# Layer 0: the weighing between the two heads' scores also in the steps with three search tiles

### What does this kernel compute?

```python
xf = (x * cw[:, :, None, None]).reshape(B, C, N).transpose(0, 2, 1)
Q, K, V = (heads_split(xf @ W.T + b) ...)
scores = jnp.einsum('bhnd,bhmd->bhnm', Q, K) / d ** 0.5
bias = (1.0 - mf[:, :, :, None] * mf[:, :, None, :]) * NEG
w = jax.nn.softmax(scores + bias, axis=-1)
attn = jnp.einsum('bhnm,bhmd->bhnd', w, V)
attn = attn.transpose(0, 2, 1, 3).reshape(B, N, C) @ Wo.T + bo
y = _layernorm(xf + attn, gamma, beta)
```

### What does the change do?

In `step` of TensorE the condition that picks the special order of steps with three search tiles is replaced by False, so that they run in the order of all others.

```diff
-                    three = None not in tiles
+                    three = False
                     scores(mb, s, 0)
                     extra(kind, mb, s)
                     if t == NT - 1 and ahead(kind, u):
                         turn_maxima(it + 1)
                     if three:
                         search_at(0)
                     filler(kind, mb, s, 0)
                     if extra_unit(kind, s) == ("sp", 0):
                         spatial(kind, mb)
                     if not three:
                         search_at(0)
...
                         weigh_before()
                         scores(mb, s, 1)
                         search_at(1)
                         filler(kind, mb, s, 1)
                         search_at(2)
                     else:
                         scores(mb, s, 1)
                         search_at(1)
                         weigh_before()
                         search_at(2)
                         filler(kind, mb, s, 1)
```

### Where does the old version spend its time?

How to read it: one execution, slowest core, us unless ns; L and a number is a source line. 1 busy time by engine, 2 the same in 40 slices (tenths; PEclk the granted TensorE clock), 3 DMA queues, 4 the chain that set the end, 5 groups by cost and what they waited for, 6 DMA issues and landing times. The chain is left out here.

```text
span 3821.8 us, 49967 instructions
## 1 busy us (share of the span) xinstructions
PE 3656.2 (96%) x14840; PEld 2130.8 (56%) x14840; DVE 2171.0 (57%) x2762; ACT 1949.0 (51%) x2831; POOL 1853.8 (49%) x1003
## 2 busy tenths in 40 slices
PE   5889999999999999999999778999999999999997
PEld 4556556556566565565565334555555555555554
DVE  5353553644643634635534435686868686868676
ACT  2334444454454454454544535575757575757564
POOL 0566687686786786876877610030303030303030
PEclk8999999999999999999999899999999999999999
DMA  6445445464454456355454132254536363636352
GB/s 216 130 139 150 152 118 153 142 169 134 136 178 130 127 159 178 107 158 156 128 154 109 48 118 73 78 157 136 176 113 193 105 195 102 198 96 201 93 161 88
DMA packets 250136, 530.43 MB, mean 139 GB/s; under 512 B 45265, under 2 KB 51025, under 8 KB 247793
## 3 DMA queue, kind: packets, MB, share of 16 engines
q1 hardware_dynamic: 249840, 526.82, 46.9%
HBM read 326.65 MB, written 115.34 MB: 116 GB/s over the span
## 5 line engine op out<-in xcount | busy, mean ns | idle before, releaser
L1443 POOL TENSOR_TENSOR zacc<-zacc,prob 128x1024 f32<-128x1024 f32 x434 | 1037.8, 2395 | 281.3 <-ACT prob L924 281.3
L924 ACT ACTIVATE prob<-ps_t 128x1024 f32<-128x1024 f32 x512 | 524.8, 1025 | 1015.8 <-PE ps_o L743 504.6
L1255 DVE TENSOR_REDUCE nmax<-ps_s 128x1 f32<-128x1024 f32 x504 | 616.5, 1223 | 721.0 <-PE ps_s L727 719.4
L2023 ACT ACTIVATE prob<-ps_s,nmax 128x1024 f32<-128x1024 f32 x512 | 569.6, 1113 | 502.7 <-DVE nmax L2151 498.2
L2151 DVE TENSOR_REDUCE nmax<-ps_s 128x1 f32<-128x1024 f32 x512 | 602.5, 1218 | 221.4 <-PE ps_s L1840 206.0
L1852 PE MATMUL ps_o<-prob,vs 128*64 128x512 f32 x2048 | 500.3, 609 | 6.0 <-DVE vs L2162 5.1
L743 PE MATMUL ps_o<-prob,vt 128*64 128x512 f32 x2048 | 498.8, 608 | 1.1 <-ACT prob L924 1.1
L707 PE MATMUL ps_t<-qa,ka 128*128 128x512 f32 x1024 | 458.3, 448 | 28.4 <-ACT prob L924 17.7
L708 PE MATMUL ps_t<-qb,kb 70*128 70x512 f32 x1024 | 409.0, 399 | 0.0
L2330 POOL TENSOR_TENSOR al<-stage,ah 128x1024 fp32r<-128x1024 f32 x32 | 76.1, 2379 | 644.1 <-ACT ah L2071 644.1
L727 PE MATMUL ps_s<-ka,qa 128*128 128x512 f32 x1008 | 345.1, 424 | 30.9 <-DMA ka<-mask_rows 25.0
(11 more groups left out here) (243 smaller groups left out, 5357.3 us busy)
## 6 DMA issues: line engine op xcount, KB each, us to landing
wm<-split_weights SPq DMA_DIRECT2D x114, 512.0 KB, 4.5
split_queries_keys<-sh SPq DMA_DIRECT2D x128, 256.0 KB, 2.1
split_queries_keys<-sl SPq DMA_DIRECT2D x128, 256.0 KB, 2.2
wqk<-split_qk_weights SPq DMA_DIRECT2D x60, 512.0 KB, 4.4
xraw<-in_x SPq DMA_DIRECT2D x8, 2048.0 KB, 7.7
qa<-split_queries_keys SPq DMA_DIRECT2D x32, 512.0 KB
ka<-split_queries_keys SPq DMA_DIRECT2D x32, 512.0 KB
qb<-split_queries_keys SPq DMA_DIRECT2D x32, 512.0 KB
```

What stands on the lines that cost most here:

```text
L924: act.activation(prob[SLOT[i]][:], ps_t[:], ACT.Exp).then_inc(exp_ok, 1)
L1255: dve.tensor_reduce(nmax[:, at:at + 1], home_of[:], AX_X, ALU.max, negate=True).then_inc(max_ok, 1)
L1443: pool.tensor_tensor(zacc[j][:], zacc[j][:], prob[SLOT[2 * s + j]][:], ALU.add).then_inc(zacc_ok, 1)
L2023: act.activation(prob[SLOT[i + j]][:], ps_s[j][:], ACT.Exp, bias=nmax[:, n:n + 1], accum_out=zsum[:, n:n + 1]).then_inc(exp_ok, 1)
```

### How long did it take before?

| what | value |
|---|---|
| time, median of 3 runs (lowest to highest) | 3817.44 us (3813.28 to 3819.81) |
| the profiled execution's own time | 3824.07 us |
| its span | 3821.8 us |
| TensorE busy with matmuls | 3656.2 us (96%) |
| VectorE busy | 2171.0 us (57%) |
| ScalarE busy | 1949.0 us (51%) |
| GpSimd busy | 1853.8 us (49%) |
| 950 to 1240 us, in layer 0: TensorE busy | 288.69 of 290.00 us |
| the same stretch: VectorE, ScalarE, GpSimd | 137.25, 136.48, 211.85 us |

### Did it help?

The edit cost 1.9% of the run time.

| what | before | after |
|---|---|---|
| median of the runs (lowest to highest) | 3816.84 us (3813.28 to 3819.81) | 3890.82 us (3884.94 to 3894.05) |
| profiled execution: time, span | 3824.07, 3821.8 us | 3894.05, 3892.2 us |
| TensorE busy with matmuls | 3656.2 us (96%) | 3686.1 us (95%) |

The median before is of four runs, the three above and one more. The change made the kernel slower by 74.0 us by the two medians; the measured ratio is 1.0187 (95% interval 1.0175 to 1.0200), and the quotient of the two medians, 1.0194, lies inside that interval. The waits of TensorE in the 32 steps of all images of layer 0 (from 101 to 2208 us before and from 104 to 2282 us after) name about half of it: they add up to 47.1 us before and 83.1 us after. First before, then after: what TensorE was about to do, the engine and line that released it, the wait in total, its count and the longest.

A forecast was written before the change was run, and what follows sets the result against it. The prediction took TensorE to bound layer 0, so that only its new waits count; the terms summed to 50 us, scaled to 45 us for overlap. It forecast 3862 us, 8 times in 10 between 3838 and 3884 us.

The forecast's parts named there:

- TensorE bounds layer 0: In layer 0 matmuls follow nearly without a gap; work is unchanged, so only new waits of TensorE count.
- 0.15 us in some 89 steps, 13 us: Steps with fp32r fillers: the second search tile waits for VectorE's maximum of the first, losing some 0.15 us each, 13 us.
- 0.5 us at each of 31 turns of the maxima: At t = 7 the last search tile stands too close ahead of the turn: 0.5 us in each of 31 pairs, 16 us.
- 0.8 us more at the 7 turns behind step 6: Channel sums ahead of VectorE's last maximum add about 0.8 us; part of a term of 13 times, 10 us.
- 0.8 us more also at the turn of step 15: Lowered x at step 14, 1.28 us, ahead of the last maximum adds about 0.8 us; part of 13 times, 10 us.
- Step 6, a PSUM bank that VectorE empties late: Spatial matmuls wait for a bank emptied behind step 5's last maximum and two channel sums: 1 to 2 us, 7 times, 10 us.
- Step 13, for a bank behind the late maximum: At step 13 a bank stands behind the late maximum, which adds about 4 us.
- The 7 steps without filler: The 7 steps that have no filler add about 2 us.
- Earlier exponentials give back 5 us: Exponentials that start earlier may give back 5 us against the added waits.
- The sum of 50 us: All terms together make 50 us, scaled down a little to 45 us for waits that overlap.
- The other side: The second exponential starts earlier and frees more than the searches lose, ending near 3808 us; faster by over 0.2%: 0.07.

### Why the prediction failed in size

The main cause of the 74.0 us: the change put the search tiles where VectorE could not serve them in time. It set the last tile of each step directly ahead of the next step, with all that waits for its maximum behind it. That the weighing moved costs nothing by itself. The number that shows it: with the weighing between the two scores and only the search tiles spread at least 2.0 us apart, the kernel took 3819.52 us against 3819.49 us before.

Point by point, with the step of the prediction first:

- TensorE bounds layer 0, no work is removed, so the cost is waits. Right in the main: instruction counts are the same (14840 matmuls), and VectorE released nearly all the waits that grew. Some 12 us were not waits but a lowered clock behind them, for which the prediction had no term.
- 0.15 us in some 89 steps, 13 us, where two tiles are only a filler part apart. The term came out, 13.6 us, by 0.2 us a step in 74 steps.
- 0.5 us at each of 31 turns of the maxima, and 0.8 us more at the 7 turns behind step 6. For the turns at steps 7, 23 and 31 of the images that makes some 17 us, and they rose by 15.3 us: 0.6 us in most, which was right, and 0.85 us at step 7, so the extra there was 0.2 us and not 0.8. With only the last tile of t = 6 moved to the end, and the weighing left alone, these turns rose by 13.3 us.
- 0.8 us more also at the turn of step 15 in six images, where VectorE has another operation, the low part of x, ahead of the last maximum. Here the prediction failed. The mechanism was right, its size was not: the prediction meant 0.5 + 0.8 = 1.3 us, in six images 8 us, and the measured term was 20.6 us. The low part of x was priced by one row of before, 1.28 us, but took 3.12 us at its new time. GpSimd's addition was then running, until 1062.77 us, and VectorE's operation ended 1.1 us behind that. The price stood in the trace of before, where the same operation took 3.00 us at step 12. And the wait of 2.4 us that came of it was followed by a lower granted clock, for 1.7 us more in five of the six images. With that operation put behind the maximum, step 15 lost 20.2 us.
- Step 6, a PSUM bank that VectorE empties late: 1 to 2 us in seven images, 10 us. Right in its mechanism, small in size: 1.98 us each, 13.8 us, and twice the lowered clock, 17.8 us in all. With the two channel sums moved behind the eviction that empties the bank, the step lost 17.7 us.
- Step 13, for a bank behind the late maximum: 4 us forecast. It rose by 0.6 us in most images, 3.9 us in the seven that have filler there, and was right. Step 11, put at nothing, rose by 0.4 us in most images, 2.9 us in all.
- The 7 steps without filler: 2 us forecast. The three in the first image (steps 12 to 14) rose by 1.7 us; the four in the last image (steps 19 to 22) lie where the granted clock changed between its levels in both kernels, and show no clear term.
- Earlier exponentials give back 5 us. Not shown. The waits for exponentials did fall, from 17.7 to 12.0 us in layer 0, but they stand in the first image and the last one alone (22 before, 10 after). The 3.6 us that came back in the steps with fewer tiles came in the main at steps 1, 9 and 16, where TensorE waits for DMAs, and with only the last tile of t = 6 moved, and the weighing where it was, 6.6 us came back there.
- The sum of 50 us was scaled down to 45 for waits that overlap. That was wrong in direction: the waits stand in different steps of an engine that is hardly ever idle otherwise, so they added up, and the long ones brought the clock's cost on top. The sum missed 12.6 us at step 15, some 8 us at step 6 and 2.9 us at step 11, and with the 5 us of the scaling these are nearly all of the 29 us between 45 and 74 us; the smaller terms were off in both directions.
- The other side, that an earlier second exponential frees more than the searches lose: it did not. In the kernel with the spread tiles the weighing stood between the two scores as well, and the ratio to the kernel before was 1.0000.

On the operation that took 3.12 us, the Trainium skill (SBUF — State Buffer, section "SBUF: two separate sides") says that VectorE, for an operation with two inputs in SBUF, and GpSimd, for one that reads SBUF, take one shared pair of ports as an exclusive lock for the whole instruction, and that the later of them fully blocks. The trace agrees: the low part of x (L1214) has two such inputs, started 0.35 us behind GpSimd's addition (L1443), and ended 1.08 us behind the end of it, near the 1.28 us that it takes alone.

### What carries over to other kernels?

An order on one engine is only half of a schedule. When tiles are moved on TensorE, write down for each the interval to the next one that shares its buffer, and compare it with the round trip over the engine that reads it (here 1.94 us for a maximum of 1.23 us). Then look through that engine's own queue for what stands ahead of the answer and what behind it. If another engine may be at the same memory, price an operation by the time at which it will run, and look at all its rows of before: here they went from 1.27 to 3.38 us. And do not scale a sum down for overlap when its waits stand in different steps of an engine that is otherwise busy; a wait of 2 us cost nearly twice its length here where the granted clock fell behind it.

### What did the runs show of the hardware?

- Waits of 1.9 to 2.4 us of TensorE, in a stretch that was otherwise busy, were followed by a granted clock at the lower level in some cases and not in others: with the whole change behind the 2.4 us wait of step 15 in five of six images, and behind the 2.0 us wait of step 6 in two of seven. Each time it cost 1.6 to 1.7 us.
- Taking one wait away changed where the clock fell. When the long wait of step 15 was taken away, step 6 had the lowered clock in four images more; when step 6's wait was taken away, step 15 lost it in five images and had it in one more. Why is not shown: each edit also shifts all that follows in time. No lowered clock followed the waits of 0.6 us at the turn of step 7, nor one of 1.2 us at step 1, in the second to the seventh image of the kernel after.
- The same VectorE operation on the same data sizes took 1.27 to 1.29 us when no GpSimd operation was running at its start. Otherwise it ended 1.08 to 1.09 us behind the end of that one, and took up to 3.39 us in the kernel after.
